# Decoder layer: products of the self-attention weights made once on chip, query scaling and key squares on ScalarE

**Profiler page.** The page is one execution under the profiler, slowest core; times in us unless marked ns, Lnnn a source line. Parts: engine busy times, 40 slices in busy tenths (PEclk is TensorE's granted clock), DMA queues, the critical chain, the costliest instruction groups (busy, mean ns, idle before and its releaser), DMA issues. The chain is left out here.

```text
span 1637.6 us, 34749 instructions
## 1 busy us (share of the span) xinstructions
PE 1462.1 (89%) x9744; PEld 1207.9 (74%) x9744; DVE 1271.1 (78%) x3827; ACT 693.8 (42%) x1526; POOL 1064.3 (65%) x1023
## 2 busy tenths in 40 slices
PE   3799999999999989999999989549999999998685
PEld 2688888888888878888888877436777777776453
DVE  3688888888888888888888887445777888655586
ACT  3344444444444444444444442123444444443453
POOL 3457776776776766776776766336777777777221
PEclk8799999999999999999999997679999999999798
DMA  7342322322322312212212216758878878784896
GB/s 272 105 125 78 106 93 86 115 73 95 111 72 97 106 49 70 75 48 70 75 48 70 72 46 147 288 155 250 254 240 249 243 240 247 240 245 126 343 421 263
DMA packets 182291, 250.08 MB, mean 153 GB/s; under 512 B 30796, under 2 KB 158873, under 8 KB 177700
## 3 DMA queue, kind: packets, MB, share of 16 engines
q1 hardware_dynamic: 148500, 173.38, 34.0%
q0 software_dynamic: 27648, 69.28, 11.4%
q10 hardware_dynamic: 6032, 6.13, 1.1%
HBM read 138.03 MB, written 119.02 MB: 157 GB/s over the span
## 5 line engine op out<-in xcount | busy, mean ns | idle before, releaser
L1536 POOL DMA_INDIRECT expert_out_scratch<-y,target x320 | 318.2, 994 | 120.8 <-issue 84.6
L556 POOL DMA_INDIRECT slot_scratch<-xrow x256 | 272.5, 1064 | 187.1 <-DVE xrow L1172 115.7
L1595 PE MATMUL bank_g<-gu,x_turned 128*128 (+1 forms) x1408 | 195.0, 282 | 10.9 <-issue 5.9
L596 PE MATMUL bank_c<-wq_w,x1t 128*128 128x512 f32 x768 | 189.6, 398 | 14.8 <-DVE q_work L1014 11.7
L742 PE MATMUL bank_d<-wo_w,o2t 128*128 128x256 f32 x1536 | 196.6, 289 | 2.0 <-DVE o2t L931 2.0
L742 PEld LDWEIGHTS bank_d<-wo_w,o2t 128*128 128x128 f32 x1536 | 190.8, 196 | 2.7 <-DVE o2t L931 2.7
L1595 PEld LDWEIGHTS bank_g<-gu,x_turned 128*128 128x128 f32 x1408 | 172.3, 193 | 24.2 <-issue 22.0
L501 POOL TENSOR_TENSOR q_rs<-q_ve,minus_half 128x8 f32<-128x8 f32 x64 | 137.4, 2147 | 76.3 <-DVE q_ve L1003 72.6
L1651 ACT ACTIVATE x_turned<-bank_x 128x512 f32<-128x512 f32 x176 | 105.1, 597 | 184.2 <-PE bank_x L1577 180.5
L596 PEld LDWEIGHTS bank_c<-wq_w,x1t 128*128 128x128 f32 x768 | 142.0, 190 | 52.8 <-DVE q_work L1014 20.7
L815 ACT ACTIVATE q_work<-q_work 128x512 f32<-128x512 f32 x128 | 80.6, 630 | 168.5 <-DVE q_work L1014 168.1
(11 more groups left out here) (237 smaller groups left out, 3218.7 us busy)
## 6 DMA issues: line engine op xcount, KB each, us to landing
x_rows<-slot_scratch SPq DMA_DIRECT2D x320, 136.0 KB
results<-expert_out_scratch SPq DMA_DIRECT2D x32, 1152.0 KB, 10.3
slot_scratch<-zeros SPq DMA_DIRECT2D x16, 816.0 KB, 4.5
dp<-in_down SPq DMA_DIRECT2D x161, 64.0 KB, 9.5
slot_scratch<-zeros SPq DMA_DIRECT2D x8, 1088.0 KB, 9.8
gu<-in_gate_up SPq DMA_DIRECT2D x11, 768.0 KB, 8.6
expert_out_scratch<-y,target POOLq DMA_INDIRECT x320
token_row_scratch<-xrow SPq DMA_DIRECT2D x32, 136.0 KB, 1.8
```

The costliest lines, as they stand in the source:

```text
L556: nc.gpsimd.indirect_dma_start(out=slot_d[:, :], out_offset=bass.IndirectOffsetOnAxis(ap=xrow[slot][:, SLOT8 + k:SLOT8 + k + 1].bitcast(U3 ...
L596: last = nc.tensor.matmul(target, left[a][:, c, :], right(b, c), start=(n == 0 and c == 0), stop=(n == len(PASSES) - 1 and c == C - 1))
L1536: nc.gpsimd.indirect_dma_start(out=y_d[:, :], out_offset=bass.IndirectOffsetOnAxis(ap=target[n % 8][:, j:j + 1], axis=0), in_=y[s % 4][:, ...
L1595: mm = nc.tensor.matmul(bank_g[:, s % 2, j * P:(j + 1) * P], xt[s % 2][:, j, c, :], w, start=(c == 0), stop=(c == C - 1))
```

**Timings so far.**

| what | us |
|---|---|
| median of three runs | 1641.94 |
| the profiled execution: its time | 1639.36 |
| its span in the trace | 1637.6 |
| TensorE busy in 500 to 900 us (steady loop) | 380.44 of 400 |
| VectorE, same stretch | 353.08 |
| GpSimd, same stretch | 287.94 |
| ScalarE, same stretch | 177.82 |
| TensorE busy in 0 to 40 us (start) | 14.59 of 40 |

**Computes.**

```python
# x: (64, 64, 256), ctx: (64, 64, 256), all float32
# self-attention, one head of 256, causal in each sequence of 64
x_norm = (x - mu) / sqrt(var + eps) * gamma + beta
q, k, v = x_norm @ qkv[:, :256], x_norm @ qkv[:, 256:512], x_norm @ qkv[:, 512:]
attn = softmax(where(causal, q @ k.T / sqrt(256), -inf))
x = layernorm(x + (attn @ v) @ o_proj + x)
# cross-attention, 16 query heads, 4 key/value heads of 128, root-mean-square norm of each query and key head
q, k, v = x @ Wq + bq, ctx @ Wk + bk, ctx @ Wv + bv
q, k = rmsnorm(q) * qn_w, rmsnorm(k) * kn_w
x = layernorm(x + (softmax(q @ k.T / sqrt(128) + mask) @ v) @ Wo)
# mixture of experts: 64 experts, the best 8 of each token, and a shared one
x = layernorm(x + ffn(x))
```

**Modification.**

- At the start, TensorE turns the three parts of the self-attention weights and makes two products from them: Wq Wk^T, and 0.5 Wv Wo. The loop then projects with these two: scores are (x_norm Wq Wk^T) x_norm^T, and the attend gives half of the projected output at once. The projection has 512 columns instead of 768; the output product, two of the four transposes and the copy of the values are gone. The probabilities are no longer divided by their sum; the division is done in the residual sum, of which all is halved (and the norm's epsilon is divided by 4).
- x_norm transposed is kept whole as well as in its high and low parts: one more copy on ScalarE.
- The key squares go from GpSimd, with their sum on VectorE, to ScalarE with accumulators: four instructions in place of two.
- The scaling of the queries goes from VectorE (heads 0 to 7) and GpSimd (heads 8 to 15) to ScalarE, one instruction for each head, in four quarters. TensorE's transposes wait for each quarter.
- VectorE's residual sum of tile c stands ahead of the routing choice. Some buffers have other places, and loads of the expert weights wait for other signals; the load of the query weights waits for the products.

The diff, cut to its core:

```diff
                 if isinstance(t, int) and t == 0:
                     pe.wait_ge(sig["qkv_lo"], 1)
                 pe.wait_ge(sig["xn_lo"], t + 1)
-                product(bank_a[:, 1, :], xnt, lambda b, c: qkv_w[b][:, c, 0:2 * D]).then_inc(sig["qk_projected"], 1)
-                product(bank_a[:, 0, 0:D], xnt, lambda b, c: qkv_w[b][:, c, 2 * D:3 * D])\
-                    .then_inc(sig["v_projected"], 1)
+                product(bank_a[:, 1, :], xnt, lambda b, c: qkv_w[b][:, c, :]).then_inc(sig["qk_projected"], 1)
 
             def self_transpose(t):
                 pe.wait_ge(sig["qk_copied"], t + 1)
-                pe.wait_ge(sig["v_copied"], t + 1)
-                for c in range(2 * C):
+                for c in range(C):
                     last = nc.tensor.transpose(bank_a[:, 0, c * P:(c + 1) * P], qk[:, c * P:(c + 1) * P],
                                                identity[:, :])
                 last.then_inc(sig["qk_transposed"], 1)
             def self_score(t):
                 pe.wait_ge(sig["qkt_copied"], t + 1)
                 for c in range(C):
-                    last = nc.tensor.matmul(bank_a[:, 1, 0:P], qkt[:, c, :], qkt[:, C + c, :], start=(c == 0),
+                    last = nc.tensor.matmul(bank_a[:, 1, 0:P], tt[:, c, :], xnf[:, c, :], start=(c == 0),
                                             stop=(c == C - 1))
                 last.then_inc(sig["self_scored"], 1)
 
 
             def self_probs_transpose(t):
-                pe.wait_ge(sig["self_probs"], t + 1)
+                pe.wait_ge(sig["self_exp"], t + 1)
                 pe.wait_ge(sig["x1_lo"], t)
-                nc.tensor.transpose(bank_b[:, 0, 0:P], p1n[:, :], identity[:, :]).then_inc(sig["self_pt"], 1)
+                nc.tensor.transpose(bank_b[:, 0, 0:P], p1[:, :], identity[:, :]).then_inc(sig["self_pt"], 1)
 
             def self_attend(t):
                 pe.wait_ge(sig["self_pt_copied"], t + 1)
-                for c in range(C):
-                    last = nc.tensor.matmul(bank_b[:, 0, c * P:(c + 1) * P], v[:, c * P:(c + 1) * P], p1t[:, :],
-                                            start=True, stop=True)
-                last.then_inc(sig["self_out"], 1)
-
-            def self_output(t):
-                if isinstance(t, int) and t == 0:
-                    pe.wait_ge(sig["small_loaded"], 16 * SMALL)
-                pe.wait_ge(sig["self_ot"], t + 1)
-                for c in range(C):
-                    last = nc.tensor.matmul(bank_b[:, 0, 0:D], o1t[:, c, :], o_w[:, c, :], start=(c == 0),
-                                            stop=(c == C - 1))
-                last.then_inc(sig["self_proj"], 1)
+                nc.tensor.matmul(bank_b[:, 0, 0:D], p1t[:, :], v, start=True, stop=True).then_inc(sig["self_proj"], 1)
 
...
             def query_transpose(t, n):
-                pe.wait_ge(sig["q_normed_b" if n else "q_normed_a"], t + 1)
-
+                pe.wait_ge(sig["q_normed_b" if n else "q_normed_a"], 2 * t + 1)
                 if n:
                     pe.wait_ge(sig["qt_copied"], 2 * t + 1)
                 else:
                     pe.wait_ge(sig["k_biased"], t + 1)
                     pe.wait_ge(sig["v2_copied"], t + 1)
                 for h in range(half):
+                    if h == half // 2:
+                        pe.wait_ge(sig["q_normed_b" if n else "q_normed_a"], 2 * t + 2)
                     last = nc.tensor.transpose(bank_c[:, h // 4, (h % 4) * P:(h % 4 + 1) * P], q2s[:, n * half + h, :],
                                                identity[:, :])
                 last.then_inc(sig["q_transposed"], 1)
...
+            def fuse():
+                pe.wait_ge(sig["qkv_loaded"], 16)
+                for n, target in enumerate((bank_c[:, 0, :], bank_c[:, 1, :], bank_d[:, 0, :])):
+                    for k in range(C):
+                        for c in range(C):
+                            last = nc.tensor.transpose(target[:, k * D + c * P:k * D + (c + 1) * P],
+                                                       qkv_parts[:, c, n * D + k * P:n * D + (k + 1) * P], identity[:, :])
+                    last.then_inc(sig["fused_turned"], 1)
+                pe.wait_ge(sig["fused_copied"], 3)
+                pe.wait_ge(sig["o_loaded"], 16)
+                for c in range(C):
+                    for k in range(C):
+                        nc.tensor.matmul(bank_d[:, c, 0:D], turned[0][:, k, c * P:(c + 1) * P], turned[1][:, k, :],
+                                         start=(k == 0), stop=(k == C - 1))
+                    for k in range(C):
+                        last = nc.tensor.matmul(bank_d[:, c, D:2 * D], turned[2][:, k, c * P:(c + 1) * P], o_w[:, k, :],
+                                                start=(k == 0), stop=(k == C - 1))
+                last.then_inc(sig["fused_made"], 1)
+
             pe.wait_ge(sig["identity_made"], 1)
+            fuse()
             pipeline(pe, step)
 
         @block.scalar
...
+            def square_keys(t):
+                act.wait_ge(sig["k_biased"], t + 1)
+                if not (isinstance(t, int) and t == 0):
+                    act.wait_ge(sig["k_transposed"], t)
+                for g in range(KV):
+                    last = nc.scalar.activation(k2s[:, g, :], k2[:, g, :], ACT.Square, accum_out=k2_ss[:, g:g + 1])
+                last.then_inc(sig["k_squared"], 1)
+
+            def scale_queries(t, quarter):
+                act.wait_ge(sig["q_rstd"], 2 * t + quarter // 2 + 1)
+                for h in range(4 * quarter, 4 * quarter + 4):
+                    last = nc.scalar.activation(q2s[:, h, :], q2[:, h, :], ACT.Copy, scale=q2_rs[:, h:h + 1])
+                last.then_inc(sig["q_normed_b" if quarter // 2 else "q_normed_a"], 1)
+
...
             def step(a, b, c, d, e, f):
                 at(b, copy_qk)
-                at(b, copy_v)
+                at(d, scale_queries, 2)
+                at(b, copy_qkt)
+                at(d, scale_queries, 3)
                 at(f, route_exp)
-                at(b, copy_qkt)
                 at(d, copy_keys)
                 at(d, copy_queries, 1)
                 at(e, cross_out_high, 1)
                 at(d, copy_cross_probs)
                 at(c, copy_values)
                 at(d, cross_out_high, 0)
+                at(c, square_keys)
+                at(c, scale_queries, 0)
+                at(c, scale_queries, 1)
                 at(e, copy_x2)
                 at(c, copy_queries, 0)
-                at(b, copy_self_out)
-
-            copy("qkv_hi", flat(qkv_w[HI][:, :, :]), qkv_stage, "qkv_loaded", 16)
-
+
...
+            for n, source in enumerate((bank_c[:, 0, :], bank_c[:, 1, :], bank_d[:, 0, :])):
+                act.wait_ge(sig["fused_turned"], n + 1)
+                nc.scalar.activation(flat(turned[n]), source, ACT.Copy, scale=0.5 if n == 2 else 1.0)\
+                    .then_inc(sig["fused_copied"], 1)
+            copy("qkv_hi", flat(qkv_w[HI][:, :, :]), flat(bank_d[:, :, :]), "fused_made", 1)
 
...
             def self_normalise(t):
                 dve.wait_ge(sig["self_exp"], t + 1)
                 nc.vector.reciprocal(p1_rec[:, :], p1_sum[:, :]).then_inc(sig["self_recip"], 1)
-                dve.wait_ge(sig["self_recip"], t + 1)
-                nc.vector.tensor_scalar_mul(p1n[:, :], p1[:, :], p1_rec[:, :]).then_inc(sig["self_probs"], 1)
                 if isinstance(t, int) and t == 0:
                     low("wq_lo", flat(wq_w[LO][:, :, :]), q_work[:, :], flat(wq_w[HI][:, :, :]), "wq_hi", 1)
 
             def x1_add(t):
                 dve.wait_ge(sig["self_proj"], t + 1)
                 dve.wait_ge(sig["x_res_loaded"], 16 * t + 16)
-                nc.vector.scalar_tensor_tensor(h1[:, :], x_res[:, :], 2.0, bank_b[:, 0, 0:D], ALU.mult, ALU.add)\
+                dve.wait_ge(sig["self_recip"], t + 1)
+                nc.vector.scalar_tensor_tensor(h1[:, :], bank_b[:, 0, 0:D], p1_rec[:, :], x_res[:, :], ALU.mult, ALU.add)\
                     .then_inc(sig["h1_done"], 1)
                 dve.wait_ge(sig["h1_done"], t + 1)
-                moments(h1, h1_stat, h1_mv, h1_ve, "h1", t + 1)
+                moments(h1, h1_stat, h1_mv, h1_ve, "h1", t + 1, LN_EPS / 4)
 
...
             def key_square(t):
                 dve.wait_ge(sig["k_squared"], t + 1)
-                mean_square(k2s[:, :, :], k2_ss[:, :], k2_ve[:, :], "k", t + 1)
+                nc.vector.tensor_scalar(k2_ve[:, :], k2_ss[:, :], 1.0 / HD, RMS_EPS, ALU.mult, ALU.add)\
+                    .then_inc(sig["k_var"], 1)
...
-            def query_norm(t):
-                dve.wait_ge(sig["q_rstd"], 2 * t + 1)
-                nc.vector.tensor_tensor(q2s[:, 0:half, :], q2[:, 0:half, :],
-                                        q2_rs[:, 0:half].unsqueeze(2).to_broadcast([P, half, HD]), ALU.mult)\
-                    .then_inc(sig["q_normed_a"], 1)
 
...
             def step(a, b, c, d, e, f):
                 at(a, x_moments)
+                at(c, x1_add)
```

(79 more changed lines are left out.)

**Estimate beforehand.** The prediction took TensorE to set the time in the steady loop; 1642 us plus 19 us for the steps and 6 us at the start gave near 1665 us. It predicted 1662 us, between 1620 and 1697 us.

**Effect.** Run time went up by 6.7%.

The changed kernel took 1751.01 us (median of 10 runs, 1747.57 to 1754.66) against 1641.05 us for the kernel before (10 runs beside it): ratio 1.0669, 95% interval 1.0648 to 1.069. It is 110 us slower. The profiled execution spans 1751.8 us, against 1637.6 us.

The account below looks back on a forecast made before the run.

Parts of the forecast that it names:

- some 3.2 us before its first four heads: Steady loop, query transposes: TensorE, free at about 666.6, gets its first four scaled heads near 669.8, after 3.2 us of waiting.
- about 1 us in the second half: Second half of a step: copy of projected queries, once covered by the output product, and scalings behind it add about 1 us.
- The squares: ScalarE, behind the attend output's eviction and ahead of the scalings: four key squares with accumulators, about 0.4 us each.
- That is about 4.0 us per step: TensorE in the steady loop: removed products, transposes and part of the attend, plus two vanished waits, save about 4.0 us.
- the two waits: TensorE waiting for VectorE's bias (1.10 us, third query product) and query scaling (0.63 us, first transposes): both go, 1.7 us.
- TensorE sets the time: Steady loop: TensorE is busy almost throughout a step of about 31.3 us and stands still in two places only.
- The sum: Per step: 4.6 us of added waits against about 4.0 us saved, a net loss of 0.6 us, 19 us over 32 tiles.
- 6 us more at the start: Kernel start: first product, at 15.39 us, must wait for 12 transposes, 3 copies and 16 matmuls, some 6 us more.
- The rival: ScalarE scalings every 0.16 us, squares overlapping: TensorE waits only 2.8 us, step 1.2 us shorter, about 1610 us; faster: chance 0.25.

**Why the prediction was wrong: the wait was there, the saving was not.**

The main cause of the measured outcome is where the query scaling and the key squares stand in ScalarE's list: behind the eviction, the copy of the cross-attention's result out of TensorE's output bank. TensorE's query transposes waited 50.3 us in 400 us for them (4.2 us a step), where they had waited 9.1 us (0.7 us a step) for VectorE. With the same instructions in another order on ScalarE, squares and scalings ahead of that eviction, the kernel took 1656.07 us in place of 1751.01; with the scaling put back on VectorE and GpSimd it took 1660.65 us.

- Forecast: TensorE would wait some 3.2 us before its first four heads, 0.4 us before the next four, and about 1 us in the second half, 4.6 us a step in all. It held. One step shows 2.88, 0.51 and 0.78 us; the mean is 4.2 us. The squares were put at 0.4 us each and take 0.29 us, the four 1.17 us; with them alone put back on GpSimd the wait fell by just that, to 1.71 us, and the kernel took 1706.49 us.
- Forecast: "That is about 4.0 us per step", 2.3 us of products and transposes that TensorE no longer makes and 1.7 us of two waits for VectorE that would go. This is the step that failed. With the weight products alone, scaling and squares both back at their old engines, a step took 30.76 us against 30.83 us: 0.07 us saved. The work did go, 2.1 us a step. But TensorE's waits rose from 19.6 to 32.6 us in 400 us, 1.0 us a step, and its matmuls ran longer at a mean clock of 0.97, by estimate 0.9 us a step. Of the two waits, 1.2 us a step on the average of the loop and not 1.7, the one for VectorE's bias went (6.6 us in 400 us, then 0.1), the one for its scaling stayed (9.1, then 9.0), and the one for its copy of the routing logits rose from 3.9 to 16.9 us. Putting the routing choice ahead of the residual sum again took that one down to 5.4 us, but TensorE then waited for GpSimd's scaling (15.2 us) and again for the bias (6.4 us), and a step took 31.01 us, at a clock of 0.99. Reading TensorE's 380 busy of 400 us as "TensorE sets the time" overlooked that its list waits for the others at each hand-over, however busy they are. With all the moves and the other order on ScalarE, VectorE was busy for only 309 and GpSimd for 240 of 400 us, and a step still took 30.98 us: TensorE waited 16.0 us for the scalings and 16.4 us for the routing logits, as VectorE itself stood still for 58.8 us waiting for the eviction, which now came late. Which chain of hand-overs sets those 30.8 us with the weight products alone was not isolated.
- Not forecast, a term put at nothing: the lower clock. In one step of the changed kernel TensorE is busy for 0.18 of 3.00 us in that wait; the transposes behind the wait still run at a clock of 1.00, and then three stretches of 1 us have 0.50, the lower of its two levels, 1.2 in place of 2.4 GHz. The six projection matmuls fall there and take 2.84 us. With 22 idle transposes put into the wait they took 1.64 us, the clock in the loop rose from 0.94 to 0.99, and the kernel took 1718.32 us: holding the clock up gave back 33 us, 1.05 us a step. The Trainium skill describes the pattern in "TensorE: Matmul & The Clock Gate", section "HAM oscillation — how this bites in real kernels": in a loop whose turns each hold a long enough wait, every turn after such a wait starts at the lower clock. The trace agrees that the drop follows the wait and goes again within the step, but not that the work starts slow: the drop came some 1.9 us after work had resumed.
- The sum: forecast 4.6 of waits less 4.0 saved, 0.6 us a step; measured 3.48. By TensorE's busy and idle time in 500 to 900 us, its idle time rose by 3.12 us a step (1.51 to 4.63 us: the new waits, less the old ones) and its busy time by 0.36 us (29.32 to 29.68 us), although work had been taken from it: the lower clock made longer what was left.
- Forecast: 6 us more at the start. It was 9.3 us up to the first cross scores; the first projection begins at 26.44 us in place of 15.39 us, behind the transposes, copies and products of the weights. With the weight products alone, where the loop takes no longer than before, the first cross scores come 10.5 us later and the kernel takes 1.0078 times the time.
- The rival, a gain through a scaling every 0.16 us on ScalarE, did not come: eight take 2.44 us, one every 0.29 us.

The direction was right, the size was not: 110 us where 20 were forecast.

**What to carry to other kernels.**

Before moving work to an engine with idle time, look at the place that it gets in that engine's list: what stands ahead of it there, and what waits for it. Here the same small instructions, on an engine that was 44% busy, made a step 3.5 us longer than before in one order and 0.15 us longer in another. A saving in the busiest engine's work need not shorten the step where that engine also waits for others: here 2.1 us of work less gave 0.07 us. Measure the saving alone, with the other parts of the change undone. A new wait on TensorE can cost more than its length: here work behind it ran at the lower clock, and filling the wait gave back 1.05 us a step.

**What the runs showed of the hardware.**

- ScalarE's small activations with a scale for each partition last 0.39 us each (392 ns, mean of 512), but follow one another every 0.29 us (eight in 2.44 us). In the Trainium skill, "ScalarE: Activation LUTs", section "What ACT_TABLE_LOAD costs", an activation takes 186 ns and 0.833 ns an element, 93 ns more for a pointer operand, and neighbours overlap by 93 ns; for 128 elements an estimate from that page is 386 ns long and 293 ns apart. The trace agrees.
- A square of 128 elements with an accumulator is two instructions, 0.31 and 0.20 us long, and the pairs follow one another every 0.29 us too: such a square with its sum takes no more of the engine than one scaled copy.
- Adding 22 transposes a step to TensorE made the kernel 33 us faster (1751.01 to 1718.32 us), with the granted clock in the loop at 0.99 in place of 0.94.
- The clock can fall behind short waits too: with the weight products alone, in one of two neighbouring steps with waits of 0.2 to 0.9 us each, it stayed at 1.00; in the other, with waits of 0.3 to 0.8 us, it was 0.54 from 685 to 688 us.
